# Moving column boundaries between the engines of an attention loop, and a join of maxima one product later

## What was changed

The loop takes 444 pairs instead of 422, so 466 single keys instead of 510. The third bank has 494 columns instead of 512, so the middle one has 348 instead of 330; the 144 added columns shift with the edge, and GpSimd's part is `ADDED_AT` = 716 instead of 698 columns (still 420 in the very last tile). The ScalarE exponentials are 860 and 494 columns instead of 842 and 512. A head's `join_parts` comes one turn later, behind the third product that opens that turn.

```diff
-PAIRS = 422
+PAIRS = 444
 LEAD_PAIRS = BANK
 ...
 POOLW_LAST = 420
-EDGES = (0, BANK, N - BANK, N)
+THIRD = 494
+EDGES = (0, BANK, N - THIRD, N)
 ADDED = 144
 ...
                     ahead, pairs, before = after_tile(h, i), pairs_beside(h, i), tile_before(h, i)
                     if before:
                         third_product(*before)
+                        maxed = pairs_beside(*before)
+                        if maxed and maxed[1] == TILES - 1:
+                            join_parts(maxed[0])
                     if i == (LAG if h < HEADS else LAST_LAG) - 1:
                         copy_sums(h - 1)
                     if ahead:
                         single_maximum(*ahead)
                     if pairs:
                         pair_maximum(*pairs)
-                        if pairs[1] == TILES - 1:
-                            join_parts(pairs[0])
```

## The program it belongs to

```python
n, d = x.shape                       # 1354, 128
h = Wq.shape[0] // d                 # 8
q = (x @ Wq.T).reshape(d, n, h)      # 128 heads
k = (x @ Wk.T).reshape(d, n, h)
v = (x @ Wv.T).reshape(d, n, h)
a = jnp.einsum('dnh,dmh->dnm', q, k) * d ** (-0.5)
a = a + adj + adj
a = jax.nn.softmax(a, axis=2)
out = jnp.einsum('dnm,dmh->dnh', a, v)
return out.reshape(n, h * d) @ Wo.T
```

## Where the time went without the edit

| | |
|---|---|
| median of three runs | 401.86 us (401.40 to 401.92) |
| the profiled execution's own time | 401.77 us |
| its span | 400.0 us |
| PE / DVE / ACT / POOL busy, share of the span | 98% / 94% / 92% / 82% |
| from 150 to 250 us, of 100 us: PE / DVE / ACT / POOL busy | 99.77 / 99.53 / 99.60 / 96.21 us |
| one head in the loop (V product at 190.83 us, the next at 210.33 us) | 19.50 us |
| granted TensorE clock in the loop | 1.00 |

### Profiler output for the unedited kernel

The page is one execution under the profiler, slowest core; times in us unless marked ns, Lnnn a source line. Parts: engine busy times, 40 slices in busy tenths (PEclk is TensorE's granted clock), DMA queues, the critical chain, the costliest instruction groups (busy, mean ns, idle before and its releaser), DMA issues. The chain is left out here.

```text
span 400.0 us, 12261 instructions; the slowest of 8 cores (399.0 to 400.0 us)
## 1 busy us (share of the span) xinstructions
PE 390.3 (98%) x4614; PEld 206.3 (52%) x4614; DVE 376.4 (94%) x937; ACT 368.1 (92%) x636; POOL 328.7 (82%) x276
## 2 busy tenths in 40 slices
PE   7999989999999999999999999999999999999997
PEld 3665934554554544545455545454445454544454
DVE  8797999899999999999999999999999999999763
ACT  6868897799999999999999999999999999998871
POOL 4021465599999999999999999999999999999991
PEclk9899999999999999999999999999999999999999
DMA  5999437401010101010101010101010101010100
GB/s 149 274 350 332 138 85 154 99 20 37 17 42 12 39 14 36 16 40 12 41 12 40 12 42 13 40 13 40 13 40 13 41 12 44 18 42 13 29 2 10
DMA packets 25480, 23.94 MB, mean 60 GB/s; under 512 B 18735, under 2 KB 21977, under 8 KB 24910
## 3 DMA queue, kind: packets, MB, share of 16 engines
q1 hardware_dynamic: 25422, 23.16, 21.4%
HBM read 19.55 MB, written 3.51 MB: 58 GB/s over the span
## 5 line engine op out<-in xcount | busy, mean ns | idle before, releaser
L613 POOL TENSOR_TENSOR ring<-ring,adj_sb 124x698 f32<-124x698 f32 x176 | 296.2, 1688 | 14.1 <-ACT ring L809 5.9
L809 ACT ACTIVATE ring<-t_ps 124x842 f32<-124x842 f32 (+1 forms) x176 | 146.9, 835 | 0.1
L1382 PE MATMUL o_ps<-ring,v_sb 124*9 124x339 f32 (+4 forms) x1408 | 133.1, 450 | 1.1 <-DVE o_sb L1088 0.5
L1197 PE MATMUL s_ps<-k_ops,q_ops 63*64 63x422 f16 (+3 forms) x684 | 127.7, 438 | 0.6 <-DVE part_max L1060 0.5
L1051 DVE TENSOR_REDUCE part_max<-s_ps 128x1 f32<-128x510 f32 (+1 forms) x171 | 114.2, 668 | 1.1 <-PE s_ps L1197 0.9
L1351 PE MATMUL t_ps<-q_ops,k_ops 64*64 64x512 f16 (+1 forms) x880 | 114.6, 418 | 0.4
L1060 DVE CUSTOM_DVE_ANT_0 diff<-s_ps,diff 128x422 f32<-128x422 f32 (+1 forms) x171 | 101.3, 592 | 1.2 <-ACT diff L753 0.7
L753 ACT ACTIVATE diff<-s_ps 128x422 f32<-128x422 f32 (+1 forms) x171 | 90.5, 529 | 5.7 <-PE s_ps L1197 2.9
L1197 PEld LDWEIGHTS s_ps<-pair_ops,q_ops 63*64 63x64 f16 x342 | 31.7, 182 | 92.5 <-issue 83.5
L1197 PE MATMUL s_ps<-pair_ops,q_ops 63*64 63x422 f16 (+1 forms) x342 | 76.5, 444 | 0.5 <-ACT diff L753 0.4
L1351 PEld LDWEIGHTS t_ps<-q_ops,k_ops 64*64 64x64 f16 x880 | 53.7, 189 | 30.1 <-ACT ring L809 18.1
(11 more groups left out here) (208 smaller groups left out, 318.6 us busy)
## 6 DMA issues: line engine op xcount, KB each, us to landing
adj_sb<-in_adj_t SPq DMA_DIRECT2D x2, 2708.0 KB, 22.8
k_ops<-k_split SPq DMA_DIRECT2D x68, 42.3 KB, 2.0
q_ops<-q_split SPq DMA_DIRECT2D x32, 84.6 KB, 2.6
adj_sb<-in_adj_t SPq DMA_DIRECT2D x1, 2031.0 KB, 33.3
ring<-in_wqk SPq DMA_DIRECT2D x1, 1024.0 KB, 19.3
ring<-in_adj_mine SPq DMA_DIRECT2D x1, 1001.0 KB, 10.2
v_sb<-v_rows SPq DMA_DIRECT2D x17, 47.6 KB
o_cols<-o_sb SPq DMA_DIRECT2D x45, 11.9 KB
```

The lines of the kernel that those rows point to most:

```text
L613: tt(probs[t][A, cols], probs[t][A, cols], adj[A, t, cols], ALU.mult).then_inc(pool_probs, 1)
L809: nc.scalar.activation(probs[i][A, first:EDGES[2]], pair_ps[A, first:EDGES[2]], ACT.Exp, scale=SCALE).then_inc(exp_done, 1)
L1197: ins = mm(out[side:side + SCORE_ROWS, :], keys[:, side:side + SCORE_ROWS], moving, start=True, stop=True)
L1382: ins = mm(o_ps[32 * c:32 * c + VROW, at:at + w], v_sb[b][0:ROWS, t * VROW:(t + 1) * VROW], probs[t][0:ROWS, c0:c0 + w], start=t == 0, sto ...
```

## Measured

The edit cost 0.71% of the run time.

The changed kernel takes 404.84 us (median of five runs, beside 401.74 us for the kernel before): ratio 1.0071, 95% interval 1.0059 to 1.0083. It is slower by 3.1 us where 3.4 us less were forecast. One of the five runs, 422.27 us with the cores of one die at a granted clock of 0.89, is a slow run, and the ratio leaves it out.

What follows compares the result with a forecast made beforehand. VectorE was taken to bound the kernel at 19.50 us a head, and GpSimd after the change at 19.3 us: 3.2 us gained in all, plus 0.1 us in the quiet turns, gave 398.5 us, range 396.2 to 400.9.

Steps and rivals of the forecast that it cites:

- a join one third product later: On VectorE, once a head: the join no longer waits for the pair maximum to end, 0.18 us more gained.
- VectorE as the bound of the kernel before: In the loop VectorE's three large operations follow each other without a gap, 1.71 us a tile, 19.50 us a head.
- 11 x 1.71 + 0.27 + 0.42: VectorE's head: eleven tiles of 1.71 us, a join at 0.27 us, the copy of the sums at 0.42 us of slot.
- The price of the columns on VectorE and GpSimd: VectorE: 40 columns fewer, 0.46 us a head less; GpSimd: product from 698 to 716 columns, 0.45 us a head more.
- The next bound: GpSimd becomes the bound at 19.3 us a head, leaving a gain of 0.2 us a head; ScalarE stays under it.
- 18.9 + 0.45: GpSimd's head: 18.9 us now, products and V product, plus 0.45 us for the added columns; given as 19.3 us.
- The way to a slower kernel that was named: A GpSimd column costs more than its mean, or a late product stalls weighted sums and copy: 19.6 us a head, 403.5 us.
- VectorE's relief down to GpSimd's bound: VectorE alone would need 18.86 us a head, but GpSimd holds it at 19.3: gain 0.2 us a head, 3.2 us in all.
- the quiet turns: The quiet turns at the end of the kernel gain 0.1 us.

## Review

### Why the prediction was wrong

**The join was priced as work of VectorE and not as the start of a transfer: this is the main cause.** The prediction said that a join one third product later saves 0.18 us of waiting a head. On VectorE that is nearly so: its slot fell from 0.27 to 0.13 us. But its result goes to a DMA that places the maxima for the next head, and TensorE cannot begin that head before it lands, 3.8 to 3.9 us after the issue in the placements shown above. The join began 0.59 us after the pair maximum's slot instead of 0.18, and TensorE's weight loads waited 8.5 us for the placement (4.8 with the join put back), its matmuls 3.1 us (none). With the join put back and all columns moved the kernel took 401.77 us instead of 404.84: 3.07 us, the whole loss. With the later join and the old columns it took 406.90 us, 5.0 over the kernel before; with the join one single maximum (0.56 us) later still, 414.12 us, 9.3 over the changed kernel. The price is not one number: the same move cost 5.0 us with the old columns and 3.1 with the new, so the moved columns, which gain nothing by themselves, win back 2.1 us of it. The trace of before had the sign: TensorE waited for that placement in nine heads, 1.8 us in all, so it had next to no slack.

**VectorE as the bound of the kernel before: right.** The prediction summed 11 x 1.71 + 0.27 + 0.42 = 19.50 us for a head. With nine of eleven weighted sums shortened on TensorE, the kernel before still ran 19.50 us a head, and VectorE was busy 99.53 of 100 us in it as before.

**The price of the columns on VectorE and GpSimd: right.** 40 columns fewer were priced at 0.46 us a head, 0.042 us a tile; two successive third products of the changed kernel begin 1.67 us apart on VectorE (187.32 and 188.99 us) where it was 1.71. With TensorE's weighted sum moved behind its diff and single scores, so that it waited for VectorE's third product, a head took 0.48 us less with the moved columns (20.02 against 20.50). GpSimd's product went from 1688 to 1728 ns, 0.04 us a tile as forecast.

**The next bound: the wrong one was named.** The prediction had GpSimd bind at 19.3 us a head, and left 0.2 us of gain. (Its own terms, 18.9 + 0.45, add up to 19.35 us and would have left 0.15.) TensorE was passed by because its columns stay the same in sum, and ScalarE because it can run a turn in 1.67 us. What binds is a chain through both: shifted scores, added adjacency, weighted sum and diff scores on TensorE, then relu, third and long exponential on ScalarE, 3.53 us for two turns, 19.4 us for a head. No engine's sum shows it (TensorE itself often ran a turn in 1.70 to 1.73 us, 18.7 to 19.0 us a head); in the view of waits it is TensorE's weight loads waiting for the long exponential, 35.3 us in 131 turns with the join put back, 16.9 us in 69 before. The kernel before repeated the same steps in 3.50 or 3.51 us in 71 of 152 cases and only once in less. With its weighted sums shortened by 0.09 us of slot (0.68 to 0.59), 51 of 151 took 3.40 or 3.41 us, so the weighted sum is part of the chain. Relus on ScalarE two turns apart, first of the kernel before, then with its weighted sums shortened:

```profile
213.97 0.52 ACT L753 ACTIVATE diff<-s_ps 128x422 f32<-128x422 f32 x1
...
217.48 0.52 ACT L753 ACTIVATE diff<-s_ps 128x422 f32<-128x422 f32 x1
```

```profile
213.58 0.52 ACT L753 ACTIVATE diff<-s_ps 128x422 f32<-128x422 f32 x1
...
216.98 0.52 ACT L753 ACTIVATE diff<-s_ps 128x422 f32<-128x422 f32 x1
```

The floor of the kernel before is 11 x 1.755 = 19.3 us, only 0.2 us under VectorE's 19.50. The change raised it: a wider relu (slot 0.44 instead of 0.42 us) and a wider long exponential (0.88 instead of 0.87 us), with the third exponential's slot 0.02 us shorter against them. The 444 pairs, which widen the relu, bring most of it: alone they already made two turns 3.53 us. So VectorE's relief ended where it began: with the join put back a head took 19.50 us, and the kernel 401.77 us. Shortening nine weighted sums of eleven on TensorE in that kernel took it to 396.65 us. There GpSimd, with its full 716 columns, ran half of the heads in 19.08 to 19.11 us, so the 19.3 us taken for its bound was 0.2 too high: eleven products with a mean of 1.73 us began 1.71 us apart, since the end of one overlaps the start of the next.

**The way to a slower kernel that was named** (a late GpSimd product holding up the weighted sums) did not occur: GpSimd itself still waited for the long exponential, 4.1 us before and 4.1 us after. That its 403.5 us lies near the measured 404.84 is chance.

In sum: the forecast of 398.5 us is 401.9 less 3.2 (VectorE's relief down to GpSimd's bound) and 0.1 (the quiet turns), rounded. Measured: without the later join the relief brought at most 0.1 us, and the later join cost 3.1.

Busy time alone does not tell what a shorter operation is worth. With the moved columns and the join put back, TensorE was busy 99.99 of 100 us (from 150 to 250 us), ScalarE 99.93, VectorE 99.01 and GpSimd 98.28; in the kernel before TensorE was busy 99.77. Shortening TensorE's weighted sums alone took 5.1 us off the one kernel and 0.8 off the other.

### What to carry to other kernels

Before an operation is moved because its engine wins time, follow its result to the one who waits for it: a join of 0.13 us that starts a transfer of 3.8 us is priced by when it starts. If the trace of before shows waits for that transfer, however short, most of a delay can come back in every round: 0.41 us cost 0.34 us a head with the old columns and 0.20 with the new, and another 0.56 us cost 0.62. And when the engine that sets the pace is relieved, the next bound is not always the next fullest engine: write down the loops that run through several engines, divide each by the number of turns that it spans, and compare that with the sums.

### What the runs showed of the hardware

The way from the issue of two small placements to the start of the weight load that needs them took 3.80 us (before), 3.84 (after), 3.87 (join later still) and 3.91 us (join put back): one placement each, in loops that were held up in different places. With the weighted sums shortened and the moved columns, GpSimd's successive products began 1.71 us apart (eleven in 18.87 us) at a mean duration of 1.73 us, so a sum of its durations overstates what it needs.
